# A graph layer's tail: where the fourth block is finished and where the last block is recombined

## The edit

In the fourth block VectorE only scales the quarters (function scale). GpSimd then adds s (add_own_fourth), ScalarE takes relu in place (relu_fourth), and GpSimd adds x (add_x_fourth), in two rounds of two quarters. Those quarters are stored on a semaphore of GpSimd's. In the last block the identity products on TensorE and the copies of P6, P7 and P5 on ScalarE are gone; VectorE recombines as in the other blocks (combine_shared, combine_11, combine_21, combine_12) between the steps of finish, and reads the reciprocal degrees from PSUM. On TensorE the product that spreads them now stands ahead of P2; on ScalarE the copy of P1 of the last block stands behind the spread, which stands behind two of the four relu.

```diff
--- before.py
+++ after.py
@@ -129,19 +129,17 @@
         rdeg_wide = h_t[:, 0]
         x_last = h_t[:, 1].rearrange("p c n -> p (c n)").rearrange("p (h e n) -> p h e n", h=2, e=2)
         spread = xs[:, 0, 0:COLS]
-        p5_last = xs[:, 0, COLS:COLS + HALF]
-        rdeg_last = xs[:, 1, 0:COLS]
 
         def comb(b, i):
             if b == BLOCKS - 1:
-                return p5_last if i == 5 else comb_last[:, i - 1, :]
+                return comb_last[:, i - 1, :]
             return comb_wide[:, i - 1, 0:WIDTHS[b]]
 
         def x_out(b):
             return x_last if b == BLOCKS - 1 else x_wide[:, :, :, 0:WIDTHS[b]]
 
         def rdeg_of(b, side):
-            return rdeg_last[:, side * HALF:(side + 1) * HALF] if b == BLOCKS - 1 else rdeg_wide[:, side, 0:WIDTHS[b]]
+            return misc[:, side * HALF:(side + 1) * HALF] if b == BLOCKS - 1 else rdeg_wide[:, side, 0:WIDTHS[b]]
 
         def quarter(b, side, half):
             return comb(b, ((1, 3), (2, 4))[side][half])
...
         block = ctx.enter_context(nc.Block())
 
         def x_cols(b):
             return slice(STARTS[b], STARTS[b] + WIDTHS[b])
+
+        def own(b, side, half):
+            g, n = STARTS[b] // D, WIDTHS[b] // D
+            return xs[:, g:g + n, half * COLS + side * D:half * COLS + (side + 1) * D]
+
+        def wide(ap):
+            return ap.rearrange("p (g n) -> p g n", n=D)
 
         @block.sync
         def _(sp):
@@ -276,10 +280,14 @@
             load_x(7)
             for step in range(RAWS, 2 * UNITS):
                 load_raw(step)
-            for b in (BLOCKS - 2, BLOCKS - 1):
-                for k, (side, half) in enumerate(QUARTERS):
-                    sp.wait_ge(out_ready, 4 * b + k + 1)
-                    sp.dma_start(out[:, half, side, x_cols(b)], x_out(b)[:, half, side, :]).then_inc(stored_last, 16)
+            b = BLOCKS - 2
+            for k, (side, half) in enumerate(QUARTERS):
+                sp.wait_ge(fourth_out, k + 1)
+                sp.dma_start(out[:, half, side, x_cols(b)], x_out(b)[:, half, side, :]).then_inc(stored_last, 16)
+            b = BLOCKS - 1
+            for k, (side, half) in enumerate(QUARTERS):
+                sp.wait_ge(out_ready, 4 * (b - 1) + k + 1)
+                sp.dma_start(out[:, half, side, x_cols(b)], x_out(b)[:, half, side, :]).then_inc(stored_last, 16)
             sp.wait_ge(stored_last, 128)
 
         @block.gpsimd
@@ -356,6 +364,27 @@
                     pool.wait_ge(stored, 64 * (b + 1))
                     pool.dma_start(x_out(b + 1), x_t[:, :, :, x_cols(b + 1)]).then_inc(xt_landed, 16)
 
+            def add_own_fourth(k):
+                b = BLOCKS - 2
+                side, half = QUARTERS[k]
+                c = quarter(b, side, half)
+                pool.wait_ge(scaled_ready, 4 * b + k + 1)
+                nc.gpsimd.tensor_tensor(wide(c), wide(c), own(b, side, half), ALU.add).then_inc(fourth_pre, 1)
+
+            def add_x_fourth(k):
+                b = BLOCKS - 2
+                side, half = QUARTERS[k]
+                target = x_out(b)[:, half, side, :]
+                pool.wait_ge(fourth_relu, k + 1)
+                nc.gpsimd.tensor_tensor(target, quarter(b, side, half), target, ALU.add).then_inc(fourth_out, 1)
+
+            pool.wait_ge(xt_landed, 16 * (BLOCKS - 1))
+            for k in (0, 2):
+                add_own_fourth(k)
+                add_own_fourth(k + 1)
+                add_x_fourth(k)
+                add_x_fourth(k + 1)
+
         @block.scalar
         def _(act):
             def normalise(g):
@@ -432,24 +461,25 @@
                 for b in range(BLOCKS - 1):
                     if u == FIRST[b + 1] + 1 and b == 0 or u == FIRST[b + 1] and b > 0:
                         take_p1(b)
-            b = BLOCKS - 1
-            take_p1(b)
-            act.wait_ge(product_done[P6], BLOCKS)
-            nc.scalar.copy(comb(b, 3), product_out(b, P6)).then_inc(u2_held, 1)
-            act.wait_ge(product_done[P7], BLOCKS)
-            nc.scalar.copy(comb(b, 2), product_out(b, P7)).then_inc(u3_held, 1)
+            def relu_fourth(k):
+                side, half = QUARTERS[k]
+                c = quarter(BLOCKS - 2, side, half)
+                act.wait_ge(fourth_pre, k + 1)
+                nc.scalar.activation(c, c, ACT.Relu, bias=zero_col[:, 0:1]).then_inc(fourth_relu, 1)
+
+            act.wait_ge(zero_ready, 1)
+            relu_fourth(0)
+            relu_fourth(1)
             act.wait_ge(rdeg_ready, BLOCKS)
-            act.wait_ge(zero_ready, 1)
             act.wait_ge(ident_ready, 1)
-            act.wait_ge(pre_ready, 8)
+            act.wait_ge(pre_ready, 4)
             for c in range(4):
                 last = nc.scalar.activation(spread[:, c * P:(c + 1) * P], ident[:], ACT.Relu, bias=zero_col[:, 0:1],
                                             scale=rdeg[:, c:c + 1])
             last.then_inc(diag_ready, 1)
-            act.wait_ge(product_done[P5], BLOCKS)
-            nc.scalar.copy(comb(b, 5), product_out(b, P5)).then_inc(p5_held, 1)
-            act.wait_ge(rd_last_in_psum, 1)
-            nc.scalar.copy(rdeg_last, misc[:, :]).then_inc(rd_last_ready, 1)
+            take_p1(BLOCKS - 1)
+            relu_fourth(2)
+            relu_fourth(3)
 
         @block.vector
         def _(dve):
@@ -582,44 +612,31 @@
                 dve.wait_ge(u4_ready, b + 1)
                 nc.vector.tensor_tensor(comb(b, 3), product_out(b, P3), comb(b, 3), ALU.add).then_inc(c12_ready, 1)
 
-            def own(b, side, half):
-                g, n = STARTS[b] // D, WIDTHS[b] // D
-                return xs[:, g:g + n, half * COLS + side * D:half * COLS + (side + 1) * D]
-
-            def wide(ap):
-                return ap.rearrange("p (g n) -> p g n", n=D)
-
-            def add_self(b, k):
+            def scale(b, k):
                 side, half = QUARTERS[k]
                 c = quarter(b, side, half)
-                summed = c
                 if b == BLOCKS - 1:
                     dve.wait_ge(rd_last_ready, 1)
-                    if k == 0:
-                        dve.wait_ge(c22_ready, BLOCKS)
-                    elif k == 3:
-                        dve.wait_ge(unit_done, UNITS)
-                    else:
-                        dve.wait_ge(product_done[P2 if k == 1 else P4], BLOCKS)
-                    if k > 0:
-                        summed = product_out(b, (P2, P4, P3)[k - 1])
                 else:
                     dve.wait_ge(rd_landed, 16 * (b + 1))
-                    dve.wait_ge((c22_ready, c11_ready, c21_ready, c12_ready)[k], b + 1)
-                nc.vector.scalar_tensor_tensor(out=c, in0=summed, scalar=unscale_col[:, 0:1], in1=rdeg_of(b, side),
+                dve.wait_ge((c22_ready, c11_ready, c21_ready, c12_ready)[k], b + 1)
+                nc.vector.scalar_tensor_tensor(out=c, in0=c, scalar=unscale_col[:, 0:1], in1=rdeg_of(b, side),
                                                op0=ALU.mult, op1=ALU.mult).then_inc(scaled_ready, 1)
+
+            def finish(b, k):
+                side, half = QUARTERS[k]
+                c = quarter(b, side, half)
+                target = x_out(b)[:, half, side, :]
+                n = 4 * (b if b < BLOCKS - 1 else b - 1) + k + 1
+                scale(b, k)
                 dve.wait_ge(scaled_ready, 4 * b + k + 1)
                 nc.vector.tensor_tensor(wide(c), wide(c), own(b, side, half), ALU.add).then_inc(pre_ready, 1)
-
-            def finish(b, k):
-                side, half = QUARTERS[k]
-                target = x_out(b)[:, half, side, :]
                 if b == BLOCKS - 1:
                     dve.wait_ge(xt_last_landed, 16)
                 else:
                     dve.wait_ge(xt_landed, 16 * (b + 1))
-                dve.wait_ge(pre_ready, 4 * b + k + 1)
-                nc.vector.scalar_tensor_tensor(out=target, in0=quarter(b, side, half), scalar=0.0, in1=target,
+                dve.wait_ge(pre_ready, n)
+                nc.vector.scalar_tensor_tensor(out=target, in0=c, scalar=0.0, in1=target,
                                                op0=ALU.max, op1=ALU.add).then_inc(out_ready, 1)
 
             nc.vector.memset(ones[:], 1.0).then_inc(ones_ready, 1)
@@ -685,24 +702,22 @@
                         combine_12(b)
                     for k in range(4):
                         if b < BLOCKS - 2 and u == LAST[b] + 4 + k:
-                            add_self(b, k)
                             finish(b, k)
                 if u == UNITS - 2:
-                    add_self(BLOCKS - 2, 0)
-                    finish(BLOCKS - 2, 0)
-            add_self(BLOCKS - 2, 1)
-            finish(BLOCKS - 2, 1)
+                    scale(BLOCKS - 2, 0)
+                    scale(BLOCKS - 2, 1)
+            scale(BLOCKS - 2, 2)
+            scale(BLOCKS - 2, 3)
             b = BLOCKS - 1
             degree(b)
-            for k in range(2, 4):
-                add_self(BLOCKS - 2, k)
-                finish(BLOCKS - 2, k)
```

(45 more changed lines are left out.)

## What the kernel has to compute

```python
def reference(x, adj, W_self, b_self, W_nb, b_nb, W_comb, b_comb):
    h = jnp.maximum(_layernorm(x, axis=-1), 0.0)          # x: 4096 x 256, f32
    mask = (adj > 0).astype(h.dtype)                      # adj: 4096 x 4096, int32
    deg = jnp.sum(mask, axis=1, keepdims=True)
    agg = mask @ h / jnp.maximum(deg, 1.0)
    self_f = h @ W_self + b_self
    nb_f = agg @ W_nb + b_nb
    out = jnp.concatenate([self_f, nb_f], axis=-1) @ W_comb + b_comb
    return x + jax.nn.relu(out)
```

## Baseline

| what | before |
|---|---|
| median of 3 runs | 282.93 us (282.86 to 286.51) |
| profiled execution, its own time | 283.24 us |
| span of the profile | 281.5 us |
| TensorE busy | 273.7 us, 97% |
| VectorE busy | 228.8 us, 81% |
| ScalarE busy | 179.4 us, 64% |
| GpSimd busy | 60.9 us, 22% |

### One profiled run, no edit

How to read it: one execution, slowest core, us unless ns; L and a number is a source line. 1 busy time by engine, 2 the same in 40 slices (tenths; PEclk the granted TensorE clock), 3 DMA queues, 4 the chain that set the end, 5 groups by cost and what they waited for, 6 DMA issues and landing times.

```text
span 281.5 us, 4029 instructions
## 1 busy us (share of the span) xinstructions
PE 273.7 (97%) x1508; PEld 167.1 (59%) x1508; DVE 228.8 (81%) x401; ACT 179.4 (64%) x152; POOL 60.9 (22%) x163
## 2 busy tenths in 40 slices
PE   8999797999999999999999999999999999999994
PEld 8877664866866874444444444444444444468883
DVE  3786778778864879689969889998979999699876
ACT  2538977998764865585658656665865566585140
POOL 2478988860000211001011000101000000200000
PEclk9999999999999999999999999999999999999999
DMA  7996044137433499999999999999999999993022
GB/s 250 415 423 259 0 149 151 41 119 289 171 129 149 147 365 321 395 424 428 404 392 360 411 421 405 399 346 415 403 419 421 412 388 375 419 380 154 37 95 96
DMA packets 14404, 82.86 MB, mean 294 GB/s; under 512 B 1776, under 2 KB 2288, under 8 KB 6192
## 3 DMA queue, kind: packets, MB, share of 16 engines
q1 hardware_dynamic: 11808, 73.93, 66.9%
q0 software_dynamic: 2576, 8.67, 7.8%
HBM read 78.38 MB, written 4.21 MB: 293 GB/s over the span
## 4 chain that ended last, share of the span: by engine, by line
PE 79%; POOL 8%; DVE 3%; issue 3%; DMA 3%; ACT 3%; SPq 0%; DVEq 0%
PE bank L801 58%; PE bank L780 9%; PE bank L756 6%; PE bank L747 5%; DMA xs<-x_nat 3%; POOL guess L304 2%; PE bank L736 1%; POOL square_sum L294 1%; DVE w_all L609 1%; ACT xs L364 1%; ACT mask L394 1%; POOL newton_a L308 1%; POOL newton_a L314 1%; POOL newton_b L311 1%; DVE w_all L612 1%
## 5 line engine op out<-in xcount | busy, mean ns | idle before, releaser
L801 PE MATMUL bank<-mask,ops 128*128 128x512 f16 (+1 forms) x896 | 171.1, 352 | 0.0
L394 ACT ACTIVATE mask<-raw,steep_bias 128x2048 f16<-128x2048 int32 x64 | 125.5, 1997 | 45.5 <-PE bank L801 37.0
L801 PEld LDWEIGHTS bank<-mask,ops 128*128 128x128 f16 x896 | 87.4, 98 | 82.1 <-issue 0.6
L527 DVE TENSOR_TENSOR mask<-mask 128x1024 f16<-128x1024 f16 x32 | 22.0, 686 | 14.9 <-ACT mask L394 14.9
L756 PE MATMUL bank<-h_t,w_all 128*128 128x512 f32 x64 | 29.2, 597 | 3.0 <-ACT parts L373 3.0
L780 PE MATMUL bank<-mask,ops 128*128 128x256 f16 x224 | 25.4, 273 | 0.0
L747 PE MATMUL bank<-w_all,h_t 128*128 128x256 f32 x112 | 25.3, 379 | 0.0
L780 PEld LDWEIGHTS bank<-mask,ops 128*128 128x128 f16 x224 | 21.8, 98 | 5.2 <-issue 2.9
L355 POOL DMA_DIRECT2D out<-parts x12 | 6.5, 546 | 85.0 <-DVE parts L622 85.0
L747 PEld LDWEIGHTS bank<-w_all,h_t 128*128 128x128 f32 x112 | 21.0, 190 | 4.0 <-issue 0.7
L532 DVE TENSOR_TENSOR mask<-mask 128x1024 f16<-128x1024 f16 x32 | 22.2, 693 | 1.1
(11 more groups left out here) (113 smaller groups left out, 212.3 us busy)
## 6 DMA issues: line engine op xcount, KB each, us to landing
raw<-adj_t SPq DMA_DIRECT2D x64, 1024.0 KB, 8.0
xs<-x_nat SPq DMA_DIRECT2D x8, 512.0 KB, 10.1
parts<-x_t POOLq DMA_DIRECT2D x3, 1024.0 KB, 8.9
out<-parts POOLq DMA_DIRECT2D x8, 256.0 KB, 6.6
h_t<-rd_dram POOLq DMA_DIRECT2D x3, 512.0 KB, 8.2
out<-parts SPq DMA_DIRECT2D x4, 256.0 KB, 2.1
mask<-w_own SPq DMA_DIRECT2D x1, 515.0 KB, 6.3
mask<-w_near SPq DMA_DIRECT2D x1, 512.0 KB, 4.1
```

Of the source, the lines that this page charges most:

```text
L394: nc.scalar.activation(mask[:, u % RING, A11:A22 + 1, s * COLS:(s + 1) * COLS], raw[:, step % RAWS, :].rearrange("p (q n) -> p q n", q=4), ...
L527: nc.vector.tensor_tensor(m[:, S1], m[:, A21], m[:, A22], ALU.add).then_inc(s1_ready, 1)
L801: last = nc.tensor.matmul(product_out(b, p), ops[:, o, t, part, :], mask[:, u % RING, slot, left:left + WIDTHS[b]], start=(t == 0 and part ...
```

## On the chip

New time over old: 1.0067, so slower.

| what | before | after |
|---|---|---|
| median | 283.06 us (282.86 to 286.51, 20 runs) | 285.23 us (284.76 to 286.37, 20 runs) |
| ratio, 95% interval | | 1.0067 [1.0047, 1.0087] |
| profiled execution, its own time | 283.24 us | 285.12 us |
| span of the profile | 281.5 us | 283.1 us |
| end of VectorE's last operation | 279.33 us | 280.95 us |

The changed kernel is slower: the ratio, formed over all runs, puts it at 0.67%, and the medians lie 2.17 us apart. In the profiled executions VectorE's last operation ends 1.62 us later (280.95 - 279.33), and the store behind it takes as long as before.

The account below looks back on a forecast made before the run. VectorE was taken to set the end: near 278.7 us, about 282.3 us without collisions; GpSimd holds of 0.6 and about 1 us gave 283.9 us, at 0.6. Forecast 283.7 us, between 281.9 and 286.3.

Parts of the forecast that it names:

- the time without collisions: Whole kernel if GpSimd and VectorE do not hold each other up: about 282.3 us.
- The collision: GpSimd's eight additions against VectorE operations reading two SBUF tiles: the engines cannot read side by side, near 283.9 us, chance 0.6.
- The hold ahead of the degree: Last masks, before the degree: four GpSimd additions hold them up by 2.8 us, so the degree comes 0.6 us after 267.3.
- The hold in the last block: Final chain of VectorE: of the other four GpSimd additions, about 1 us falls on it.
- the forecast's sum of 1.6 us: Both delays from GpSimd's additions: 0.6 us at the degree and about 1 us on the final chain.
- The case named as the strongest way to a slower end: GpSimd's additions take twice VectorE's 0.69 us and each stops VectorE: about 3 us more, near 287 us.
- The sum without collisions: Degree at 267.3, P1 held at about 269.7, then 1.75 and 7.2 us: VectorE ends near 278.7, kernel about 282.3 us.
- The step that failed here: End of the kernel: VectorE ending near 278.7 us instead of 279.33 was taken to mean about 282.3 us.
- One reading of the kernel before: End of the kernel before: TensorE is done some two microseconds before VectorE's last quarter ends at 279.33 us.

## Review

### Why the range held, and which terms of the forecast were off

The forecast was 283.7 us, between 281.9 and 286.3. The measured 285.23 us lies inside, 1.5 us above the forecast: the direction was right, and the loss of 2.17 us is more than twice the 0.8 us that was forecast. The range also held the time without collisions (about 282.3 us), so the number alone does not confirm the mechanism; the runs below do.

**The main cause.** The change made the kernel slower (285.23 us against 283.06, ratio 1.0067 [1.0047, 1.0087]) because GpSimd's additions of 128x512 f32 and VectorE's operations with two SBUF inputs hold each other up. With those additions cut to one column, so that the s and x of the other columns are left out, and all else as in the change, the kernel took 283.08 us, a ratio to before of 1.0009 [0.9993, 1.0025]: 2.15 us of the loss of 2.17 hang on them.

**The collision was foreseen as the likeliest case, and it came.** It was put at 0.6 that the two engines would hold each other up. After the change four mask operations took 1.64 to 1.76 us instead of 0.69, and those were the four under GpSimd's first four additions. Operations of 128x256 f32 with one large input in PSUM kept 0.42 and 0.47 us under the same kind of addition, and one with two SBUF tiles took 0.86 us instead of 0.42. The Trainium skill, SBUF — State Buffer, section "SBUF: two separate sides", says that VectorE and GpSimd share a pair of ports as an exclusive lock for whole instructions, and that a VectorE operation with two SBUF inputs takes part in it against a GpSimd operation that reads SBUF. The trace agrees: 1.75 us against 0.69 with two SBUF inputs, no change with one of them in PSUM. The two engines take turns almost wholly: alone, one mask operation starts 0.61 us after another (259.58, 260.19) and one addition 1.23 us after another (271.90, 273.13), 1.84 us together, and under each other a pair comes every 1.7 us (masks at 259.41, 261.10, 262.77).

**The hold ahead of the degree was put too small.** This step failed: each addition was taken at VectorE's 0.69 us as a lower bound, 2.8 us for four, so that the degree would come 0.6 us after its undisturbed time. The four mask operations lost 4.2 us in all (about 1.06 us each, 0.95 the last). An undisturbed GpSimd addition takes 1.27 us by the trace, and 1.71 us where it alternates with a VectorE operation. VectorE had 2.24 us to spare ahead of the degree when nothing collided; most of the rest came through, and the degree moved from 267.23 us (additions of one column) to 268.89, by 1.66 us. About 0.7 us of this stands in the program's order: TensorE had the product for the degree done at 268.19 us, and VectorE did two scalings first. To take the degree ahead of these scalings was not tried.

The Trainium skill, GPSIMD Engine Reference, section "Performance versus the Vector engine", has about 2.6 cycles an element for such an addition; at 1.2 GHz that is an estimate of 1.1 us for 512 elements, and the trace's 1.27 us lies near it, 0.2 us above.

**The hold in the last block was put too large.** It was put at about 1 us. Only one step of the last block was held, for 0.44 us, because VectorE's four shared additions and its scaling read PSUM, and most of GpSimd's last four additions ran while VectorE waited for P1 or did these. With 1.66 us ahead of the degree the two holds make up the 2.08 us by which VectorE ends later than with additions of one column (280.95 against 278.87).

That the two holds come near the forecast's sum of 1.6 us is in part luck: the first was 1.1 us longer than forecast, the second 0.6 us shorter. The case named as the strongest way to a slower end, with additions twice as long that each stop VectorE, near 287 us, came half: the additions took 1.27 us, 1.8 times VectorE's 0.69, but of the last four only one held a step of the last block.

**The sum without collisions held for VectorE and missed for the time.** VectorE was to end near 278.7 us; with additions of one column it ended at 278.87, though its four shared additions took 2.08 us there (269.57 to 271.65), not about 1.75, as the second waited for the first. That was to give 282.3 us, and the kernel took 283.08. The step that failed here is the one from VectorE's end to the time: it set the median of 282.93 against the end in an execution that itself took 283.24. And there is more time outside the span: in the profiled executions 283.24 - 281.5 = 1.7 us before, but 2.0 us after (285.12 - 283.1) and with additions of one column (283.02 - 281.0). So without collisions the change breaks even. One reading of the kernel before was off as well, without effect on the sum: TensorE ends 1.6 us before VectorE there (277.74 against 279.33 us), not some two.

**Giving the recombinations back was no gain by itself.** With the last block's part alone the kernel took 285.63 us, 1.0101 [1.0066, 1.0136], and VectorE, without a gap from 267.93 us on, ended 1.91 us later than before. With the fourth block's part alone it took 284.04 us, 1.0042 [1.0020, 1.0064], although VectorE had eight operations fewer: three masks took 1.75 us and the fourth 1.64, and TensorE waited for them. Each part alone makes the kernel slower. Together the relief pays for the recombinations, and the collisions remain as the loss.

**ScalarE's order is a smaller part.** With ScalarE's copy of P1 put ahead of the spread of the reciprocal degrees the kernel took 284.30 us, about 0.9 us less than with the change, and still 1.0053 [1.0032, 1.0073] of before. Some of the gain went to a new collision: a step of the last block that reads two SBUF tiles took 1.30 us instead of 0.43, as it now ran under GpSimd's additions.

Left open: why more of the time lies outside the span where GpSimd has additions at the end, whole or of one column. Over all runs it is about 0.2 us more: 2.03 us on average after the change, 1.81 in the runs of the kernel before beside the experiments. Of the mechanism, it was not tried whether the holder is the reading of SBUF or another part of the GpSimd addition; the traces show which VectorE operations are held, and that cutting the additions to one column frees them.

### What to carry to other kernels

An addition moved from VectorE to GpSimd was no relief here while VectorE worked on operations with two SBUF inputs: each of the first four moves saved 0.69 us and took about 1.06 us back from whatever VectorE did next. Count such a move by what VectorE runs in that stretch: operations with a large input in PSUM were not held here (0.42 us), and waits lose nothing, so GpSimd's work belongs under these. And look at who waits for the operations held up; here it was the last masks, and through them the degree on which the whole last block hung.

### What was not expected of the hardware

- The engines alternate: under two running queues each mask operation came about 1.7 us after the one before it (259.41, 261.10, 262.77), and neither engine overtook the other. The profile shows the wait as busy time (1.75 us), not as idle time with a releaser, so the view of waits does not name the collision.
- The addition that started at 268.39 us, while VectorE was scaling the last quarter of the fourth block, took 1.71 us, and the next one, with no such operation beside it, 1.26: the hold goes both ways.
